# Expert stage: activation products on GpSimd, weight products in the middle of the searches

**Profiler page.** One profiled execution on the slowest core, in us unless ns is written; L12 is line 12 of the kernel. 1 busy time (PEld: TensorE's weight loads), 2 busy tenths in 40 slices (PEclk: granted clock), 3 DMA queues, 4 the chain that ended last, 5 costly groups with the idle time before them and its releaser, 6 DMA issues.

```text
span 1677.4 us, 51427 instructions
## 1 busy us (share of the span) xinstructions
PE 1269.2 (76%) x19515; PEld 1047.7 (62%) x19515; DVE 1462.0 (87%) x6158; ACT 896.9 (53%) x1363; POOL 401.4 (24%) x776
## 2 busy tenths in 40 slices
PE   3856799999999993148886796686886866967645
PEld 2543799999999993014455574474565654755544
DVE  5574699999999995883999999999999999999953
ACT  2664899898888971333453353452633633534201
POOL 0010000000000005201453362352432633623330
PEclk9966899999999997555677787787877977877767
DMA  7999221212121204101000000000000000000000
GB/s 185 159 209 237 85 86 45 86 45 86 45 87 45 87 3 138 38 25 34 2 2 14 2 14 9 8 15 3 14 14 2 15 15 2 15 14 2 14 13 7
DMA packets 36354, 80.60 MB, mean 48 GB/s; under 512 B 7514, under 2 KB 26509, under 8 KB 35980
## 3 DMA queue, kind: packets, MB, share of 16 engines
q1 hardware_dynamic: 27544, 53.27, 9.0%
q0 software_dynamic: 3744, 22.14, 6.9%
q10 hardware_dynamic: 4820, 1.85, 0.5%
HBM read 85.22 MB, written 13.95 MB: 59 GB/s over the span
## 4 chain that ended last, share of the span: by engine, by line
DVE 38%; PE 7%; issue 5%; ACT 2%; POOL 1%; DVEq 0%; POOLq 0%; DMA 0%; ACTq 0%
DVE f_idx L1433 5%; DVE f_oa L1484 5%; DVE f_zr L1422 4%; DVE f_idx L1428 4%; DVE f_top L1426 3%; DVE f_top L1418 3%; PE f_psb L1255 3%; DVE f_cr L1453 2%; DVE f_cr L1457 2%; PE f_psb L1245 2%; DVE f_wob L1481 2%; DVE f_ob L1482 2%; DVE f_best L1451 1%; DVE f_ob L1480 1%; PE f_pss L1164 1%
## 5 line engine op out<-in xcount | busy, mean ns | idle before, releaser
L528 ACT ACTIVATE g_amask<-yT,g_nv 128x1664 fp8e4<-128x1664 f32 x256 | 407.4, 1670 | 49.9 <-PE g_acc L606 40.8
L1245 PE MATMUL f_psb<-f_wob,f_oa 92*128 92x32 f16 x1664 | 92.6, 188 | 168.3 <-DVE f_oa L1484 160.4
L606 PE MATMUL g_acc<-g_xo,g_amask 128*128 128x132 f16 (+1 forms) x3584 | 216.3, 216 | 2.8 <-DVE g_amask L577 2.8
L606 PEld LDWEIGHTS g_acc<-g_xo,g_amask 128*128 128x128 fp8e4 x3584 | 203.7, 96 | 3.1 <-DVE g_amask L577 3.0
L1245 PEld LDWEIGHTS f_psb<-f_wob,f_oa 92*128 92x128 f16 x1664 | 90.0, 104 | 172.1 <-DVE f_oa L1484 163.0
L606 PE MATMUL g_acc<-g_xo,adjT 128*128 128x66 f16 x4576 | 168.3, 193 | 7.9 <-DMA g_nv<-negv 7.9
L561 DVE TENSOR_SCALAR g_dmask<-yT,g_nv 128x1664 fp8e4<-128x1664 f32 x160 | 166.1, 1080 | 0.0
L606 PEld LDWEIGHTS g_acc<-g_xo,adjT 128*128 128x128 fp8e4 x4576 | 151.3, 97 | 8.6 <-DMA g_nv<-negv 8.6
L577 DVE SCALAR_TENSOR_TENSOR g_amask<-g_amask,adjT 128x832 uint32<-128x832 uint32 x128 | 130.4, 1019 | 12.1 <-ACT g_amask L528 12.0
L606 PE MATMUL g_acc<-g_xo,g_dmask 128*128 128x132 f16 (+1 forms) x2176 | 134.9, 206 | 0.0
L606 PEld LDWEIGHTS g_acc<-g_xo,g_dmask 128*128 128x128 fp8e4 x2176 | 127.2, 96 | 0.0
(11 more groups left out here) (258 smaller groups left out, 3164.8 us busy)
## 6 DMA issues: line engine op xcount, KB each, us to landing
yT<-in_adj POOLq DMA_DIRECT2D x25, 831.8 KB, 11.0
g_xo<-scratch_x SPq DMA_DIRECT2D x16, 858.0 KB, 6.0
yT<-scratch_u SPq DMA_DIRECT2D x16, 832.0 KB, 4.5
f_x<-scratch_x SPq DMA_DIRECT2D x26, 128.0 KB, 2.1
out<-f_x SPq DMA_DIRECT2D x25, 128.0 KB, 1.7
scratch_x<-wqT SPq DMA_DIRECT2D x6, 429.0 KB, 12.4
p_xs<-in_x SPq DMA_DIRECT2D x3, 768.0 KB, 8.1
r_xs<-in_x SPq DMA_DIRECT2D x3, 768.0 KB, 7.4
```

Source lines behind the costliest of these rows:

```text
L528: ins = s_.activation(buf[n][:, c, :], ub[s], ACT.Sign, bias=nv[s][:, UNIT * j + c:UNIT * j + c + 1], scale=-1.0, saturate=False)
L606: return t_.matmul(acc[s][:, b, at:at + cols], weights, moving, start=first, stop=False, skip_group_check=True)
L1245: last = t_.matmul(bank[:].rearrange("p (b m g) -> p b m g", b=EB, g=QUAD)[:, :, m, :], oa[:, at // QUAD].rearrange("p a g -> p (a g)"), w ...
```

**Old kernel.**

- three runs: 1676.68, 1676.88, 1679.66 us, median 1676.88
- profiled execution: 1679.18 us, span 1677.4 us
- VectorE (DVE) busy: 1462.0 us, 87%
- TensorE (PE) busy: 1269.2 us, 76%
- ScalarE (ACT) busy: 896.9 us, 53%
- GpSimd (POOL) busy: 401.4 us, 24%

**Task.**

```python
q = (hidden_states @ Wq.T + bq).reshape(b, s, H, QD)          # H 8, QD 128
...
s0 = einsum('bshq,eq->bshe', l2norm(q0), l2norm(keys0))       # 128 keys each
s1 = einsum('bshq,eq->bshe', l2norm(q1), l2norm(keys1))
sc0, ix0 = top_k(s0, 16)
sc1, ix1 = top_k(s1, 16)
cs = (sc0[..., :, None] + sc1[..., None, :]).reshape(b, s, H, 256)
ci = (ix0[..., :, None] + ix1[..., None, :]).reshape(b, s, H, 256)
fs, pos = top_k(cs, 16)
fi = take_along_axis(ci, pos, axis=-1)
w = softmax(fs, axis=-1)
inner = einsum('bsd,bshkd->bshk', hidden_states, expert_down[fi])
out = einsum('bshk,bshko->bso', gelu(inner) * w, expert_up[fi])
```

**Patch.** Four things change in the expert stage. The factor 4096 of the weights is applied by ScalarE when it copies the merged weights, not to the reciprocal sums on VectorE, and the inverse factor moves from the products to the copy of the result. The products leave VectorE: ScalarE copies each part of the scatter from PSUM into `hh`, and GpSimd multiplies it in place with the activations. `onehots` is split: `expand` (digits, low weights, one-hots of b, both weight products) runs after six of the eight pairs of searches, and only the one-hots of a stay at the end. TensorE and ScalarE do the transposes and merges between parts of the queries, and statistics and deviations later; GpSimd's `prepare` is split and its work reordered to match.

```diff
+MIDDLE = 6
 # TensorE
                 def scatter(g):
+                    pe.wait_ge(S_["wlow"], g + 1)
                     pe.wait_ge(S_["oh"], g + 1)
...
                         if q == 3:
-                            pe.wait_ge(S_["prod"], 2 * G * g + 2 * G + 1)
+                            pe.wait_ge(S_["copied"], 2 * G * g + 1)
...
                     if more:
-                        queries(g + 2)
+                        queries(g + 2, range(0, 2))
                     transposes(g)
                     if more:
-                        statistics(g + 2)
+                        queries(g + 2, range(2, 4))
                     merges(g)
                     if more:
-                        deviations(g + 2)
+                        queries(g + 2, range(4, H))
+                        statistics(g + 2)
                     inner(g)
                     if more:
+                        deviations(g + 2)
                         scores(g + 2)
 # ScalarE
-                        s_.activation(res[:, t, :], ps_b[1 + t][:, 0:D], ACT.Copy).then_inc(S_["res"], 1)
+                        s_.activation(res[:, t, :], ps_b[1 + t][:, 0:D], ACT.Copy, scale=1.0 / WSCALE).then_inc(S_["res"], 1)
+                def copies(g):
+                    act.wait_ge(S_["fin"], G * g)
+                    for q in range(2 * G):
+                        t, n = q // 2, q % 2
+                        act.wait_ge(S_["sct"], 2 * G * g + q + 1)
+                        s_.activation(hh[:, t, :, n * (P // 2):(n + 1) * (P // 2)],
+                                      ps_b[q % 3][:].rearrange("p (b n) -> p b n", b=EB), ACT.Copy).then_inc(S_["copied"], 1)
...
                 def turn(g):
-                    queries(g + 2)
+                    queries(g + 2, range(0, 2))
                     transposed(g)
+                    queries(g + 2, range(2, 4))
+                    merged(g)
+                    queries(g + 2, range(4, H))
                     statistics(g + 2)
-                    merged(g)
+                    inner(g)
                     deviations(g + 2)
-                    inner(g)
                     scores(g + 2)
                     weights(g + 1)
+                    copies(g)
                     results(g)
 # VectorE
-                def onehots(g):
+                def expand(g):
...
-                    lk(v.tensor_tensor(wl[:], ps_b[0][0:KR, :], wh[:], ALU.subtract))
+                    lk(v.scalar_tensor_tensor(wl[:], ps_b[0][0:KR, :], WSCALE, wh[:], ALU.mult, ALU.subtract))
                     for b in range(EB):
                         lk(v.tensor_scalar(ob[:, b, :], eb[:], float(b), None, ALU.is_equal), wait=b == EB - 1)
...
+                def onehots(g):
                     for a in range(EA):
                         last = v.tensor_scalar(oa[:, :, a, :], ea[:].rearrange("p (m g) -> p m g", g=QUAD), float(a), None, ALU.is_equal)
                     last.then_inc(S_["oh"], 1)
...
                     topk(g + 1, range(0, 1))
                     totals(g, 0)
-                    if not first:
-                        products(g - 1)
                     totals(g, 1)
-                    topk(g + 1, range(1, 2))
-                    totals(g, 2)
-                    topk(g + 1, range(2, U // 2))
+                    topk(g + 1, range(1, MIDDLE))
+                    expand(g)
+                    topk(g + 1, range(MIDDLE, U // 2))
                     for t in range(G):
                         select(g + 1, t)
...
                     onehots(g)
 # GpSimd
+                def products(g):
+                    pool.wait_ge(S_["gelu"], QUAD * (4 * g + 4) + 2 * QUAD)
+                    for q in range(2 * G):
+                        t, n = q // 2, q % 2
+                        hold(pool, S_["copied"], 2 * G * g + q + 1)
+                        at = t * (P // QUAD) + n * HALF_G
+                        o = hh[:, t, :, n * (P // 2):(n + 1) * (P // 2)]
+                        g_.tensor_tensor(o, o, k.acts[:, :, at:at + HALF_G].rearrange("p b m g -> p b (m g)"), ALU.mult).then_inc(S_["prod"], 1)
...
                 def turn(g, first=False, more=True):
+                    keepers(g)
+                    if not first:
+                        products(g - 1)
                     normalise(g)
                     if not first:
                         results(g - 1)
+                    sums(g + 1, 0)
+                    if more:
+                        lows(g + 2)
                     if more:
                         prepare(g + 2)
-                    for t in range(G):
-                        sums(g + 1, t)
+                    sums(g + 1, 1)
                     arguments(g + 1, 0)
                     pool.wait_ge(S_["oh"], g + 1)
                     arguments(g + 1, 1)
```

More of the change, by code:

```diff
@@ L1113, in experts @@
             "top", "pool", "csum", "esum", "sel", "arg", "expd", "wgtd", "masked", "mstep", "tr", "trout", "mrg", "whd",
-            "oh", "ostep", "sct", "prod", "fin", "inner", "gelu", "res", "resd", "mgd")}
+            "oh", "ostep", "ones0", "wlow", "copied", "sct", "prod", "fin", "inner", "gelu", "res", "resd", "mgd")}
         in_up = sem("f_inup")
@@ L1145, in _, with queries @@
                 t_ = nc.tensor
-                def queries(g):
-                    for h in range(H):
+                def queries(g, heads):
+                    for h in heads:
                         n = h % 2
@@ L1280, in _ @@
                 for g in range(2):
-                    queries(g)
+                    queries(g, range(H))
                     statistics(g)
@@ L1354, in merged @@
                     act.wait_ge(S_["mrg"], g + 1)
-                    s_.activation(wh[:], ps_b[0][0:KR, :], ACT.Copy).then_inc(S_["whd"], 1)
+                    act.wait_ge(S_["wlow"], g)
+                    s_.activation(wh[:], ps_b[0][0:KR, :], ACT.Copy, scale=WSCALE).then_inc(S_["whd"], 1)
                     s_.activation(eu[:], ps_b[1][0:KR, :], ACT.Copy).then_inc(S_["eud"], 1)
@@ L1464, in totals @@
                         v.tensor_reduce(zsum[:], be[:], AX.X, ALU.add).then_inc(S_["mstep"], 1)
-                    elif step == 1:
-                        dve.wait_ge(S_["mstep"], 3 * g + 1)
+                    else:
+                        dve.wait_ge(S_["mstep"], 2 * g + 1)
                         v.reciprocal(zsum[:], zsum[:]).then_inc(S_["mstep"], 1)
-                    else:
-                        dve.wait_ge(S_["mstep"], 3 * g + 2)
-                        v.tensor_scalar(zsum[:], zsum[:], WSCALE, None, ALU.mult).then_inc(S_["mstep"], 1)
-                def onehots(g):
-                    lk = chain(dve, S_["ostep"], 4 + EB, g)
+                def expand(g):
+                    lk = chain(dve, S_["ostep"], 3 + EB, g)
                     dve.wait_ge(S_["whd"], g + 1)
                     dve.wait_ge(S_["eud"], g + 1)
+                    dve.wait_ge(S_["sct"], 2 * G * g)
                     lk(v.tensor_scalar(eb[:], eu[:], EB - 1, None, ALU.bitwise_and), wait=False)
                     lk(v.tensor_scalar(ea[:], eu[:], 3, None, ALU.logical_shift_right), wait=False)
-                    lk(v.tensor_tensor(wl[:], ps_b[0][0:KR, :], wh[:], ALU.subtract))
+                    lk(v.scalar_tensor_tensor(wl[:], ps_b[0][0:KR, :], WSCALE, wh[:], ALU.mult, ALU.subtract))
                     for b in range(EB):
                         lk(v.tensor_scalar(ob[:, b, :], eb[:], float(b), None, ALU.is_equal), wait=b == EB - 1)
-                    lk(v.tensor_tensor(wob[0][:], ob[:], wh[:].unsqueeze(1).to_broadcast([KR, EB, KT * GT]), ALU.mult))
-                    v.tensor_tensor(ob[:], ob[:], wl[:].unsqueeze(1).to_broadcast([KR, EB, KT * GT]), ALU.mult)
+                    v.tensor_tensor(wob[0][:], ob[:], wh[:].unsqueeze(1).to_broadcast([KR, EB, KT * GT]), ALU.mult).then_inc(S_["ones0"], 1)
+                    dve.wait_ge(S_["ones0"], g + 1)
+                    v.tensor_tensor(ob[:], ob[:], wl[:].unsqueeze(1).to_broadcast([KR, EB, KT * GT]), ALU.mult).then_inc(S_["wlow"], 1)
+                def onehots(g):
                     for a in range(EA):
@@ L1485, in onehots @@
                     last.then_inc(S_["oh"], 1)
[L1487 to L1498, removed]
                 v.nop().then_inc(S_["z_free"], H)
@@ L1507, in _, with turn @@
                 invert(1)
-                def turn(g, first=False, more=True):
+                def turn(g, more=True):
                     topk(g + 1, range(0, 1))
                     totals(g, 0)
-                    if not first:
-                        products(g - 1)
                     totals(g, 1)
-                    topk(g + 1, range(1, 2))
-                    totals(g, 2)
-                    topk(g + 1, range(2, U // 2))
+                    topk(g + 1, range(1, MIDDLE))
+                    expand(g)
+                    topk(g + 1, range(MIDDLE, U // 2))
                     for t in range(G):
@@ L1525, in turn @@
                     onehots(g)
```

(22 more changed lines are left out.)

**Outcome.** Change in run time: -1.6%.

The kernel takes 1652.41 us (median of four runs, 1650.15 to 1653.42) against 1678.27 us for the kernel before on the same chip: ratio 0.9843, 95% interval 0.9826 to 0.9861. That is 25.9 us less. The profiled execution took 1650.15 us, span 1648.3 us, 29.1 us less than the span before.

A forecast was written before the change was run, and what follows sets the result against it. VectorE was taken to bound the expert stage, busy for nearly all of a turn of some 66 us. Sum: 1677 - 43 (work leaving VectorE) + 12 (running beside GpSimd, short waits) - 2 (tail), about 1644 us, range 1628 to 1664.

The forecast's parts named there:

- What leaves VectorE: Expert stage: four activation products, dropped scaling and short candidate waits leave VectorE, about 3.7 us a turn, 43 over twelve turns.
- The digits in mid search come in time: Merged digits ready at about 1182, VectorE reaching expand at 1183.7 after six search pairs; no wait or a short one.
- the terms named for it: GpSimd up to the masked weights: mask 2.2 us, four products at 1.2 each, normalising 5.3; ready at about 1168.5, not 1176.2.
- The path from there to the copied expert numbers: From masked weights to digits: merges ahead of most queries and statistics cut 17.7 us to about 13.
- The feared wait of 10 us a turn: Digits keep their old delay, VectorE waits 10 us a turn for 3.7 saved, about 1750 us; slower overall had chance 0.08.
- 1 us a turn for running beside GpSimd: Two 2.29 us weight products on VectorE now run beside GpSimd's work; with short waits 1 us a turn, 12 us.
- The tail: End of the kernel: gains a copy and a slower product, costing 1 to 2 us.
- The sum: Whole kernel: 1677 - 43 + 12 - 2, about 1644 us; faster 0.87, within 0.2% 0.05, slower 0.08.
- 1.2 from a longer row: Each GpSimd activation product estimated at 1.2 us, scaled as 1.88 x 512/800.

**Why the prediction was right.**

The main cause of the 25.9 us gained: the four activation products left VectorE, which sets the length of every turn, and the engines that took them had room. Over ten turns the products had taken 25.7 us of VectorE's work and 7.9 us of waiting for the scatter; with a dropped scaling and a dropped wait for candidates, 36.8 us went, and 12.5 us came back because GpSimd held VectorE's digits (the instructions that split the expert numbers into a and b and make the one-hots of b). The difference, 24.3 us, is within 0.3 us of what ten turns lost (656.24 to 631.65). With the products alone put back on VectorE the kernel took 1672.5 us instead of 1652.4, and the rest of the change without them was worth only 4.8 us.

- **What leaves VectorE, forecast as 3.7 us a turn and 43 us in all.** The size a turn was right (36.8 in ten). Twelve was one too many: between the first and the last full turn's one-hots lie eleven turns, which gives 41 us.
- **The digits in mid search come in time.** It was forecast that they arrive 27.8 us after the scatter began and VectorE 29.5 us after it. In one turn they came after 24.3 us and VectorE after 28.4, and in each of ten turns VectorE came 3.9 to 5.6 us after them. The masked weights on the way were ready after 14.4 us where 14.3 was written down; the terms named for it (2.2, four times 1.2 and 5.3) add up to 12.3 only, so that match is luck. The path from there to the copied expert numbers, put at 13 us instead of 17.7, took 9.9. The feared wait of 10 us a turn, and with it a time of about 1750 us, did not occur. Only for the last group, where no searches are left to fill the time, did VectorE wait for the digits: 22.3 us, and 16.9 before.
- **1 us a turn for running beside GpSimd, 12 us in all.** The size was near: 12.5 us in all, 1.25 in each of ten turns and none in the first and the last. The place was wrong. It was laid on the two weight products of 2.29 us, and these did not grow. The instructions that were held are the ones in front of them: the first digit instruction (mean 0.25 to 0.90 us) or the first of the one-hots of b (a set of eight 1.70 to 2.86 us), whichever meets GpSimd's 2.13 us subtraction. With that one subtraction left out, both lost all of it, ten turns were 11.7 us shorter, and the kernel took 1636.4 us.
- **The tail.** A copy and a slower product were to add 1 to 2 us. From the last full turn's one-hots to the end the spans give 63.8 us before and 62.8 after: 1 us less. What made up for the copy was not followed.
- **The sum.** It reads 1677 - 43 + 12 - 2, about 1644, but the 2 us of the tail are a cost and were taken off: with their own sign the sum is 1648, 29 us less than before and not 33. Measured in the profiled spans, ten turns gave 24.6 us, the eleventh, which has no subtraction in it, 3.2, the tail 1.0 and the start 0.4: 29.1 us. The medians differ by 25.9, since the profiled run was the fastest of its four and that of the kernel before was above its median. The terms that carry the forecast, what leaves VectorE and what the neighbourhood of GpSimd takes back, were right; the slip of sign was too small against the range to matter.

What the forecast did not see is that the two halves of the change pull against each other. Taking the products away brings VectorE to the digits just when GpSimd subtracts; with the products put back, the digits all but missed it (the first digit instruction took 2.5 us in ten turns before, 3.1 there, 9.0 in the full change). And the place in mid search gives nothing net: with digits and weight products at the end of the turn the hold vanished, VectorE waited 12.3 us in ten turns for GpSimd's candidates (the sums of scores that its last searches read) instead, and the kernel took 1652.0 us.

**What to carry to other kernels.**

When an engine is full in every slice, price a move by the busy time and the waits that leave that engine, and count the turns exactly; here the rest of the change, a new order above all, was worth 4.8 us by itself. Before moving work of VectorE beside work of GpSimd, lay the two timelines over each other at the new place and look for long GpSimd instructions there: a digit instruction of 0.25 us took up to 2.08 us beside one of 2.13. When a hold disappears and the time stays, read the idle column of the same engine, for the cost may have turned into a wait of the same size.

**What the runs showed of the hardware.**

A VectorE instruction can be held by a GpSimd one until that ends, and this shows as busy time of VectorE, not as a wait: a digit instruction on 92x512 uint16 in SBUF, 0.25 us alone, took 1.14 us and ended 0.15 us after GpSimd's subtraction. The searches (MAX8, MATCH_REPLACE8, FIND_INDEX8) ran beside GpSimd with no such growth: a FIND_INDEX8 took 289 ns on average both where a GpSimd instruction lay over nearly all of it and where none did, a MAX8 280 and 276. Neither did the subtraction with one input in PSUM grow (0.71 us in the middle of a GpSimd instruction). The Trainium skill, SBUF — State Buffer, section "Who interferes with whom", says that VectorE's two-port modes and its instructions with two SBUF inputs contend with GpSimd for a shared pair of ports, the latter when the GpSimd instruction reads SBUF; that whoever issues first has the pair for the whole instruction; and that an instruction with at most one SBUF input outside those modes does not contend. The 1.14 us, the 0.71 us and the 289 ns agree with it; that the digit instructions run in such a mode is read from no row here.

It works the other way round as well. In the kernel with the products back on VectorE, a GpSimd cast that took 0.21 us in the kernel before took 1.76, until VectorE's long product ended (1193.50 and 1193.43). The timelines of both engines:

```profile
1191.74 1.76 POOL L1571 CAST f_stdx<-f_std 128x32 f16<-128x32 f32 x1 [6.07 <-ACT f_std L1315]
...
1191.14 2.29 DVE L1498 TENSOR_TENSOR f_ob<-f_ob,f_wl 92x4096 f16<-92x4096 f16 x1
```

GpSimd's product of two 128x512 f32 tensors in SBUF took 1.27 us where VectorE's, with one input in PSUM, had taken 0.69; the forecast had put it at 1.2 from a longer row.
